# Two layers of a local transformer: weights in buffers that live through both layers, loaded one stage earlier, with the feed-forward weights split on VectorE inside the attention turns

**Trace summary.** How to read it: one execution, slowest core, us unless ns; L and a number is a source line. 1 busy time by engine, 2 the same in 40 slices (tenths; PEclk the granted TensorE clock), 3 DMA queues, 4 the chain that set the end, 5 groups by cost and what they waited for, 6 DMA issues and landing times. The chain is left out here.

```text
span 3565.8 us, 69629 instructions
## 1 busy us (share of the span) xinstructions
PE 3182.1 (89%) x28528; PEld 1695.9 (48%) x28528; DVE 2204.6 (62%) x2722; ACT 1943.0 (54%) x2409; POOL 160.0 (4%) x189
## 2 busy tenths in 40 slices
PE   3999999999999999999999786899959987889978
PEld 2544444344444443444444672121226766657757
DVE  5677777777777777787788652000046665466655
ACT  3465555655556556555565124899925752157622
POOL 0000000000000000000000102000001111021110
PEclk8999999999999999999999798999979998989989
DMA  1000000000000000000000001010010000100000
GB/s 48 8 2 6 3 2 8 2 6 3 2 6 3 2 8 2 6 3 2 2 3 2 27 35 64 27 31 25 24 52 1 1 1 30 52 1 1 1 30 24
DMA packets 23598, 49.34 MB, mean 14 GB/s; under 512 B 5679, under 2 KB 16514, under 8 KB 22146
## 3 DMA queue, kind: packets, MB, share of 16 engines
q1 hardware_dynamic: 23298, 44.97, 3.8%
HBM read 39.10 MB, written 5.83 MB: 13 GB/s over the span
## 5 line engine op out<-in xcount | busy, mean ns | idle before, releaser
L653 ACT ACTIVATE a_probs<-PS 128x1024 f32<-128x1024 f32 x928 | 949.9, 1024 | 672.4 <-PE PS L478 667.5
L491 PE MATMUL PS<-a_probs,a_V 64*64 64x512 f32 x7424 | 971.3, 591 | 42.6 <-DVE a_heads_outT L715 41.3
L748 DVE TENSOR_TENSOR a_prob_sums<-a_prob_sums,a_probs 128x1024 f32<-128x1024 f32 x512 | 627.4, 1225 | 176.2 <-ACT a_probs L653 165.5
L745 DVE SCALAR_TENSOR_TENSOR a_prob_sums<-a_probs,a_valid,a_prob_sums 128x1024 f32<-128x1024 f32 x384 | 481.0, 1253 | 55.4 <-ACT a_probs L653 44.5
L1314 ACT ACTIVATE c_probs<-PS 128x1024 f32<-128x1024 f32 (+1 forms) x416 | 381.1, 1114 | 44.5 <-PE PS L1257 41.7
L478 PE MATMUL PS<-a_Q_hi,a_K_hi 64*64 64x512 f16 x3712 | 377.4, 382 | 6.5 <-ACT a_probs L653 3.9
L491 PEld LDWEIGHTS PS<-a_probs,a_V 64*64 64x64 f32 x7424 | 280.2, 133 | 210.4 <-issue 66.6
L478 PE MATMUL PS<-a_Q_lo,a_K_hi 64*64 64x512 f16 x3712 | 375.9, 379 | 0.2 <-issue 0.2
L478 PE MATMUL PS<-a_Q_hi,a_K_lo 64*64 64x512 f16 x3712 | 374.4, 379 | 0.0
L478 PEld LDWEIGHTS PS<-a_Q_hi,a_K_hi 64*64 64x64 f16 x3712 | 115.9, 107 | 291.5 <-issue 286.5
L1267 PE MATMUL PS<-c_probs,c_Vh 128*32 128x512 f32 (+1 forms) x1664 | 224.0, 611 | 6.1 <-ACT c_probs L1314 5.3
(11 more groups left out here) (301 smaller groups left out, 4095.1 us busy)
## 6 DMA issues: line engine op xcount, KB each, us to landing
c_Qop<-q_part SPq DMA_DIRECT2D x96, 64.0 KB, 2.2
c_Kop<-k_part SPq DMA_DIRECT2D x96, 50.0 KB, 2.0
d_tables<-in_rotary_dram SPq DMA_DIRECT2D x2, 1792.0 KB, 11.7
d_wqkv<-in_l1f_wqkv_dram SPq DMA_DIRECT2D x2, 1536.0 KB, 8.0
f_w<-in_l1f_w_dram SPq DMA_DIRECT2D x2, 1536.0 KB, 6.0
X<-in_x_dram SPq DMA_DIRECT2D x1, 2048.0 KB, 8.1
out_dram<-X SPq DMA_DIRECT2D x4, 512.0 KB, 3.5
c_cT<-in_ctxT_dram SPq DMA_DIRECT2D x1, 1601.0 KB, 6.5
```

The costliest lines, as they stand in the source:

```text
L491: last = nc.tensor.matmul(m.PS[64 * h:64 * h + 64, PVB + g, :], V[e][rows, s, 64 * h:64 * h + 64], probs[n % 4][rows, h * BANK:(h + 1) * B ...
L653: nc.scalar.activation(probs[n % 4][:], m.PS[:, b0:b0 + 2, :].rearrange("p b c -> p (b c)"), ACT.Exp).then_inc(exped, 1)
L745: nc.vector.scalar_tensor_tensor(out=sums, in0=new, scalar=valid[:, s:s + 1], in1=sums, op0=ALU.mult, op1=ALU.add).then_inc(summed, 1)
L748: nc.vector.tensor_tensor(sums, sums, new, ALU.add).then_inc(summed, 1)
```

**Timings so far.**

| | before |
| --- | --- |
| time, median of 3 runs | 3567.71 us (3563.93 to 3572.36) |
| the profiled execution: its own time, its span | 3567.55 us, 3565.8 us |
| busy: TensorE, VectorE, ScalarE, GpSimd | 89%, 62%, 54%, 4% |
| first attention block: first and last instruction | 2636.6 us, 2958.7 us |
| first feed-forward block: shift matmuls begin | 2959.0 us |
| first feed-forward block: ScalarE has moved the first shifted chunk, the second | 2961.4 us, 2963.1 us |
| second attention block begins | 3098.9 us |
| statistics of the first feed-forward chunk, begin to root wanted; of the second | 7.56 us; 2.29 us |
| VectorE idle at the border in front of the LayerNorm statistics | 0.32 us |
| steady turn of attention (2803.0 to 2819.3 us) | 16.3 us |
| busy in 50 us of steady attention (2800 to 2850 us): TensorE, VectorE | 49.28 us, 34.83 us |

**Reference program.**

```python
def _layer(x, wqkv, qs, ksc, wo, lg, lb, w1, b1, w2, b2):
    h = shift_token(x)                       # second half of the columns comes from the token before
    q, k, v = split(h @ wqkv)                # 8 heads of 64
    q, k = rotary_xpos(l2norm(q) * qs, l2norm(k) * ksc)
    x = x + local_attention(q, k, v) @ wo    # windows of 128, each sees itself and the one before
    h = layernorm(shift_token(x)) * lg + lb
    a, g = split(h @ w1 + b1)                # hidden width 682, padded to 6 tiles of 128
    return x + (a * gelu(g)) @ w2 + b2

x = x + tanh(g_ffn[1]) * two_layers(layernorm(x))
```

**Modification.** The weights of a layer (projections, rotary tables, masks, and the high and low parts of the feed-forward weights) get buffers allocated once for both layers. The attention's loads are issued in the block before it: for the first layer in the LayerNorm statistics, for the second in the first feed-forward block. The feed-forward's loads are issued at the start of the attention block. Its two matrices arrive in nine pieces of 128x512 in a ring of three buffers, and VectorE splits one piece at the end of each of the turns 2 to 10, both the high and the low part. GpSimd no longer splits weights. The clearing of semaphores moves from a block of its own into the loading block of an earlier stage. The rotary tables, once loaded in two parts, are loaded in one.

```diff
-    def give_back(self, prefix):
+    def give_back(self, prefix, sp):
         ended = [self.sems.pop(name) for name in list(self.sems) if name.startswith(prefix)]
-        with self.nc.Block() as block:
-            @block.sync
-            def _(sp):
-                for sem in ended:
-                    sp.sem_clear(sem)
+        for sem in ended:
+            sp.sem_clear(sem)
...
+            m.give_back("a_", sp)
...
+RAW, W1_PARTS, W2_PARTS = 3, 6, 3
+SPLIT_AT = range(2, 2 + W1_PARTS + W2_PARTS)
...
+class LayerWeights:
+    def __init__(self, sb):
+        self.wqkv, self.tables, self.scales = sb("wqkv", [P, DK, 3 * INNER]), sb("tables", [P, 2, ST, 2, LD]), sb("scales", [P, 2, 2, LD])
+        self.masks, self.wo = sb("masks", [P, 2, 2 * P]), sb("wo", [P, 4, D])
+        self.w1_hi, self.w1_lo = sb("w1_hi", [P, DK, 2, GT, P]), sb("w1_lo", [P, DK, 2, GT, P])
+        self.w2_hi, self.w2_lo = sb("w2_hi", [P, GT, D]), sb("w2_lo", [P, GT, D])
+        self.raw = [sb(f"raw{i}", [P, BANK]) for i in range(RAW)]
+        self.b1, self.b2, self.aff = sb("b1", [P, 2, GT]), sb("b2", [P, 2, D]), sb("aff", [P, 2, DK])
+def load_attention(sp, wm, t, w, s):
+    sp.dma_start(wm.wqkv[:], w["wqkv"]).then_inc(s["w_in"], 16)
+    sp.dma_start(wm.scales[:], w["scales"].partition_broadcast(P)).then_inc(s["tables_in"], 16)
+    sp.dma_start(wm.tables[:], t["rotary"]).then_inc(s["tables_in"], 16)
+    sp.dma_start(wm.masks[:], t["masks"]).then_inc(s["rest_in"], 16)
+    sp.dma_start(wm.wo[:], w["wo"]).then_inc(s["rest_in"], 16)
+def load_ffn(sp, wm, w, l, s):
+    for dst, src in ((wm.b1, w["b1"]), (wm.b2, w["b2"].partition_broadcast(P)), (wm.aff, w["aff"])):
+        sp.dma_start(dst[:], src).then_inc(s["ffn_in"], 16)
+    for part in range(W1_PARTS + W2_PARTS):
+        if part >= RAW:
+            sp.wait_ge(s["w_split"], l * (W1_PARTS + W2_PARTS) + part - RAW + 1)
+        raw = wm.raw[part % RAW]
+        if part < W1_PARTS:
+            dst, src = raw[:].rearrange("p (k a n) -> p k a n", k=DK, a=2), w["w1"][:, :, :, part, :]
+        else:
+            t = 2 * (part - W1_PARTS)
+            dst, src = raw[:].rearrange("p (t n) -> p t n", t=2), w["w2"][:, t:t + 2, :]
+        sp.dma_start(dst, src).then_inc(s[f"raw{part % RAW}_in"], 16)
+def windowed_attention(nc, m, name, Z, wm, w, l, s):
...
-        wqkv, tables, scales = sb("wqkv", [P, DK, 3 * INNER]), sb("tables", [P, 2, ST, 2, LD]), sb("scales", [P, 2, 2, LD])
-        masks, wo = sb("masks", [P, 2, 2 * P]), sb("wo", [P, 4, D])
+        wqkv, tables, scales, masks, wo = wm.wqkv, wm.tables, wm.scales, wm.masks, wm.wo
...
-                sp.dma_start(scales[:], w["scales"].partition_broadcast(P)).then_inc(s["tables_first"], 16)
-                sp.dma_start(tables[:, :, 0:2], t["rotary"][:, :, 0:2]).then_inc(s["tables_first"], 16)
-                sp.dma_start(wqkv[:], w["wqkv"]).then_inc(s["w_in"], 16)
-                sp.dma_start(tables[:, :, 2:ST], t["rotary"][:, :, 2:ST]).then_inc(s["tables_in"], 16)
-                sp.dma_start(masks[:], t["masks"]).then_inc(s["rest_in"], 16)
-                sp.dma_start(wo[:], w["wo"]).then_inc(s["rest_in"], 16)
+                load_ffn(sp, wm, w, l, s)
...
+                def split_weights(part):
+                    n = l * (W1_PARTS + W2_PARTS) + part + 1
+                    dve.wait_ge(s[f"raw{part % RAW}_in"], 16 * (l * ((W1_PARTS + W2_PARTS) // RAW) + part // RAW + 1))
+                    if part < W1_PARTS:
+                        raw = wm.raw[part % RAW][:].rearrange("p (k a n) -> p k a n", k=DK, a=2)
+                        hi, lo = wm.w1_hi[:, :, :, part, :], wm.w1_lo[:, :, :, part, :]
+                    else:
+                        t = 2 * (part - W1_PARTS)
+                        raw = wm.raw[part % RAW][:].rearrange("p (t n) -> p t n", t=2)
+                        hi, lo = wm.w2_hi[:, t:t + 2, :], wm.w2_lo[:, t:t + 2, :]
+                    take_hi(nc.vector, hi, raw).then_inc(s["w_hi"], 1)
+                    dve.wait_ge(s["w_hi"], n)
+                    take_lo(nc.vector, lo, raw, hi).then_inc(s["w_split"], 1)
...
-                dve.wait_ge(s["tables_first"], 32 * (l + 1))
+                dve.wait_ge(s["tables_in"], 32 * (l + 1))
...
-                        dve.wait_ge(s["tables_in"], 16 * (l + 1))
...
+                    if w in SPLIT_AT:
+                        split_weights(SPLIT_AT.index(w))
...
-                for dst, src in ((w1, "w1"), (aff, "aff"), (b1, "b1")):
-                    sp.dma_start(dst[:], w[src]).then_inc(s["w1_in"], 16)
-                sp.dma_start(w2[:], w["w2"]).then_inc(s["w2_in"], 16)
-                sp.dma_start(b2[:], w["b2"].partition_broadcast(P)).then_inc(s["w2_in"], 16)
+                if after_it:
+                    load_attention(sp, wm, tables, after_it, s)
...
-                copy_first_half(0)
-                copy_first_half(1)
-                pool.wait_ge(s["w1_hi"], l + 1)
-                for t in range(GT):
-                    take_lo(nc.gpsimd, w1_lo[:, :, :, t, :], w1[:, :, :, t, :], w1_hi[:, :, :, t, :]).then_inc(s["w1_split"], 1)
-                pool.wait_ge(s["w2_hi"], l + 1)
-                take_lo(nc.gpsimd, w2_lo[:], w2[:], w2_hi[:]).then_inc(s["w2_split"], 1)
-                for c in range(2, CH):
+                for c in range(CH):
...
-                        pe.wait_ge(s["w1_split"], l * GT + t + 1)
+                        pe.wait_ge(s["w_split"], l * (W1_PARTS + W2_PARTS) + t + 1)
...
-                    pe.wait_ge(s["w2_split"], l + 1)
+                    pe.wait_ge(s["w_split"], (l + 1) * (W1_PARTS + W2_PARTS))
...
-                act.wait_ge(s["w1_in"], 48 * (l + 1))
+                act.wait_ge(s["ffn_in"], 48 * (l + 1))
...
-                dve.wait_ge(s["w1_in"], 48 * (l + 1))
-                take_hi(nc.vector, w1_hi[:], w1[:]).then_inc(s["w1_hi"], 1)
                 statistics(0)
                 stage(0)
-                dve.wait_ge(s["w2_in"], 32 * (l + 1))
-                take_hi(nc.vector, w2_hi[:], w2[:]).then_inc(s["w2_hi"], 1)
...
-    token_statistics(nc, m, "d_ln", m.X, ST)
-    m.give_back("a_")
     s = {n: m.sem(f"d_{n}") for n in ATTENTION_SIGNALS + FFN_SIGNALS}
-    with nc.sbuf_tensor("Z", [P, ST, D], fp32) as Z, nc.sbuf_tensor("shift", [P, 2, P], fp32) as shift:
+    with ExitStack() as own:
+        sb = lambda n, sh: own.enter_context(nc.sbuf_tensor(f"d_{n}", sh, fp32))
+        Z, shift = sb("Z", [P, ST, D]), sb("shift", [P, 2, P])
+        wm = LayerWeights(sb)
+        def loads(sp):
+            load_attention(sp, wm, tables, layers[0], s)
+        token_statistics(nc, m, "d_ln", m.X, ST, loads=loads)
...
-            windowed_attention(nc, m, f"d{l}", Z, tables, w, l, s)
-            shifted_ffn(nc, m, f"f{l}", Z, shift, w, l, s)
+            windowed_attention(nc, m, f"d{l}", Z, wm, w, l, s)
+            after_it = layers[l + 1] if l + 1 < len(layers) else None
+            shifted_ffn(nc, m, f"f{l}", Z, shift, wm, tables, after_it, l, s)
```

More of the change, by code:

```diff
@@ L1385 @@
     "clipped", "inverted", "united", "weighed", "normed", "masked", "maxed", "straightened", "added", "summed",
-    "rotated", "crossed", "w_in", "tables_first", "tables_in", "rest_in", "scaled", "cleared")
-def windowed_attention(nc, m, name, Z, t, w, l, s):
+    "rotated", "crossed", "w_in", "tables_in", "rest_in", "scaled", "cleared")
+class LayerWeights:
[26 more added lines that the diff above has]
+def windowed_attention(nc, m, name, Z, wm, w, l, s):
     base = l * ST
@@ L1774, with shifted_ffn @@
             "h_moved", "h_hi", "h_split")
-FFN_SIGNALS = LN_PARTS + ("up", "acted", "gated", "hid_hi", "hidden_split", "down", "biased", "f_added", "w1_in", "w2_in",
-                          "w1_hi", "w1_split", "w2_hi", "w2_split")
+FFN_SIGNALS = LN_PARTS + ("up", "acted", "gated", "hid_hi", "hidden_split", "down", "biased", "f_added", "ffn_in", "raw0_in",
+                          "raw1_in", "raw2_in", "w_hi", "w_split")
 CH = S // BANK
 SHIFT_BANKS, H_BANK, DOWN_BANK = (6, 5, 6, 6), 6, 4
-def shifted_ffn(nc, m, name, Z, shift, w, l, s):
+def shifted_ffn(nc, m, name, Z, shift, wm, tables, after_it, l, s):
     base = l * CH
@@ L1785, in shifted_ffn @@
         sb = lambda n, sh, d=fp32: own.enter_context(nc.sbuf_tensor(f"{name}_{n}", sh, d))
[L1786 to L1789, removed]
+        w1_hi, w1_lo, w2_hi, w2_lo = wm.w1_hi, wm.w1_lo, wm.w2_hi, wm.w2_lo
+        b1, b2, aff = wm.b1, wm.b2, wm.aff
         shifted = [sb(f"shifted{i}", [P, 4, D]) for i in range(2)]
```

**Forecast.** TensorE was taken to set the pace in steady attention turns (busy 49.3 of 50 us), so gains lie at block starts: 15 + 3 + 23 = 41 us, giving 3527 us, with 3515 to 3541 us to hold it 8 times in 10.

**After the run.**

| | before | after |
| --- | --- | --- |
| time, median | 3565.82 us (4 runs, 3562.77 to 3572.36) | 3522.05 us (4 runs, 3520.38 to 3526.0) |
| profiled execution: its own time, its span | 3567.55 us, 3565.8 us | 3522.89 us, 3521.0 us |
| busy: TensorE, VectorE, ScalarE, GpSimd | 89%, 62%, 54%, 4% | 90%, 63%, 55%, 4% |
| mean granted clock | 0.953 | 0.960 |

What follows compares the result with a forecast made beforehand.

Steps and rivals of the forecast that it cites:

- Attention starts: At the two layers' attention starts TensorE waits 16.9 us for wqkv; about 1 us each remains, so some 15 us go.
- The block that cleared semaphores: Between statistics and Z, the block clearing semaphores costs VectorE 3.3 us idle; a plain border about 0.3, so 3 us go.
- Feed-forward starts: In each layer's feed-forward, first matmul about 11.5 us earlier without wait and cast (6.1) and slowdown (5.3): 23 us.
- The splits behind the turns: Nine splits a layer on VectorE, 1.15 us each, fit its 1.74 us idle at a turn's end and cost nothing.
- the clock: TensorE may start with a lower clock after shorter pauses or not; left inside the range, no size given.
- The strongest way to the slower side: Splits don't fit attention turns, early transfers hold up borders: 18 turns lose over 2.5 us each; near 3575 us; slower 0.02.

**Why the prediction was right.**

**The main cause: the block starts, where TensorE no longer waits for weights to be loaded and prepared.** TensorE reached its first real matmul 38 us earlier over four block starts (7.38 + 11.58 + 7.37 + 11.66 us), of a gain of 43.8 us between the medians, 3565.82 to 3522.05 us. The forecast was 3527 us, from a sum of 15 + 3 + 23 = 41 us; the two traces differ by 41.2 us in the local transformer. That the totals agree to 0.2 us is in part luck: terms of 2 to 5 us that were not in the sum cancelled, as told below.

**Attention starts, forecast 15 us** (TensorE's waits for the projection weights wqkv, less about 1 us each). Measured 14.75 us: TensorE began to project 1.7 and 1.5 us after the block start instead of 9.1 and 8.9. With the attention's loads alone put back to the block start, in an order that brought wqkv in sooner than before, it began at 6.5 us and the kernel took 3534.38 us.

**The block that cleared semaphores, forecast 3 us.** Measured 2.77 us, VectorE's idle time before Z falling from 3.32 to 0.55 us. It was read from the two traces and not tried by itself.

**Feed-forward starts, forecast 23 us** (in each layer 6.1 us of waiting for and casting weights, and 5.3 us by which GpSimd slowed the statistics). Measured 23.24 us, 11.6 us in each layer, and the parts are as forecast, nearly: the statistics begin 6.1 us sooner after the block start, since VectorE has no weights to wait for or to cast; they take 3.0 us instead of 7.6, 4.6 us rather than the forecast 5.3, because ScalarE's table load now ends last ahead of the root; and the split of the first chunk is 0.9 us faster, which the forecast didn't have and which makes up for the 0.7 us that the statistics gave less. That GpSimd was to blame for the slow statistics was tested: with its seven subtractions made to run there again, on parts that nobody waited for, the first matmul came 6.5 us later in each layer and the kernel took 3534.54 us. The Trainium skill, "SBUF — State Buffer", section "Who interferes with whom", says that a VectorE instruction with two SBUF inputs contends with a GpSimd instruction that reads SBUF and that the one that loses waits for the whole of the other. The trace agrees: an addition on four columns, with two inputs in SBUF, took 3.34 us beside a GpSimd instruction of 3.41 us that had started 0.1 us before it, and they ended together. The operation on the mean, with a single input, was held up to 1.18 us too, which that sentence does not cover.

**The splits behind the turns, forecast free.** They are. Eighteen splits of 1.15 us stand where VectorE idled 1.74 us; the steady turn is 16.31 us in both traces. Doing each twice, 2.3 us, left the time at 3521.17 us and TensorE's steady turns at 16.31 us, so the room was even larger than the gap. The place is worth much. With the weights there but split in one go by VectorE at the feed-forward's start, the kernel took 3542.03 us, 20 us more, so fetching ahead without splitting ahead, in that order, would have lost nearly half of the gain. An order in which VectorE splits at the start only what the first matmuls need, and the rest behind the statistics, was not tried.

**What the sum did not hold, and how it evened out.** The forecast left the clock to its range. Two terms of the traces belong there. The rest of the feed-forward blocks got 2.5 and 2.4 us shorter with the same matmuls. The windows of the kernel before, then after, show why (busy us of TensorE, weight loads, VectorE, ScalarE, GpSimd, then granted clock, transfer share, GB/s); the first two of each begin near the first weight matmul, the last two lie around a pause of 2.1 us between the last two groups of matmuls:

```profile
2983.00:2988.00 5.00, 4.57 (x11) 3.60 (x12) 4.05 (x18) 2.17 (x3) 0.00 (x0) 0.50 0.00 0
2988.00:2993.00 5.00, 5.00 (x22) 4.04 (x21) 3.14 (x6) 0.69 (x1) 0.00 (x0) 0.94 0.00 0
3084.00:3089.00 5.00, 2.92 (x16) 2.47 (x15) 1.90 (x4) 0.18 (x1) 0.00 (x0) 0.86 0.00 0
3089.00:3094.00 5.00, 5.00 (x37) 5.00 (x36) 0.99 (x2) 0.00 (x0) 0.00 (x0) 0.80 0.00 0
```

```profile
2958.00:2963.00 5.00, 4.70 (x14) 3.77 (x15) 4.11 (x19) 2.17 (x3) 0.00 (x0) 0.66 0.33 134
2963.00:2968.00 5.00, 5.00 (x23) 4.00 (x23) 3.56 (x6) 1.38 (x2) 0.00 (x0) 1.00 0.00 0
3055.00:3060.00 5.00, 3.67 (x16) 2.63 (x14) 3.17 (x7) 0.92 (x2) 0.00 (x0) 1.00 0.00 0
3060.00:3065.00 5.00, 4.25 (x36) 4.28 (x37) 0.65 (x1) 0.00 (x0) 0.00 (x0) 1.00 0.00 0
```

Before, the first matmuls ran at the lower level of 1.2 GHz (0.50) for some 5 us, and the level fell again after the short pause near the block's end. After, the full 2.4 GHz is back after some 3 us and stays. The length of the start does not decide it alone: with GpSimd's subtractions back it was 19.3 us, with VectorE's splits there 20.1 us, and the rest took 113.2 us in the one and 115.9 us in the other. And with the attention's loads put back, two starts of 12.9 us were followed by 113.1 us and by 115.0 us; in the second the level fell again behind the pause. So this gain came with the shorter starts in nearly all traces but is not sure. What decides it stays open.

The second term went the other way. The second attention block lost 4.3 us: 0.7 us before its steady turns, where the clock comes up, and 3.6 us in its last 55 us, where the turns run out and the granted clock falls and rises. These are windows of the same part, 40 to 50 us and 30 to 40 us before the feed-forward begins, in the kernel before and then after:

```profile
3366.50:3376.50 10.00, 7.75 (x35) 6.08 (x34) 5.46 (x7) 6.41 (x13) 0.00 (x0) 0.66 0.00 0
3376.50:3386.50 10.00, 7.44 (x60) 6.39 (x60) 6.01 (x8) 3.25 (x8) 0.00 (x0) 1.00 0.01 2
```

```profile
3335.80:3345.80 10.00, 9.76 (x58) 8.63 (x60) 2.62 (x6) 4.25 (x8) 0.00 (x0) 0.78 0.00 0
3345.80:3355.80 10.00, 7.44 (x36) 5.57 (x35) 5.29 (x6) 4.86 (x11) 0.00 (x0) 0.74 0.01 2
```

The one spent these 20 us at a mean of 0.83, the other at 0.76, with more such stretches behind. Over the twelve attention blocks in the six traces (of both kernels and of the four variants tried) the part behind the first projection took 306.6 us once, 308.0 to 308.5 us four times, and 312.7 to 313.4 us seven times, with no splits, with splits and with doubled ones. The mean granted clock of the last 53 us goes with it in all twelve: 0.90 in the shortest, 0.87 in the four, 0.77 in the seven. So the splits are not to blame. Whether the early loads are is not settled: in the second layer the four traces with early loads all took 312.7 to 313.0 us and the two with late ones 308.5 and 306.6 us, but in the first layer the two with late loads took 313.0 and 313.3 us and those with early ones 308.0 to 308.2 us three times and 313.4 us once. If it is they, they would act through the moment at which the clock changes, since the steady turns are alike; that is argued and not shown. The Trainium skill, "TensorE: Matmul & The Clock Gate", section "Part 1: The HAM clock gate (the "warmup" mystery)", describes two states of the clock, 1.2 and 2.4 GHz, and says that the lower is the default which activity releases and that the moment of the change varies between runs. The traces agree: their clock records hold only 0.5 and 1.0, and the same matmuls got three patterns.

The strongest way to the slower side, splits that delay the rest of VectorE's turn and knock on through 18 turns for about 3575 us, did not come about: eighteen doubled splits cost nothing that was measured.

**What to carry to other kernels.**

When a stage begins with a wait for its weights and their preparation, read in the previous stage's steady turn where the engine that would prepare them idles, and put the work there in pieces that fit; give the result a home that outlives both stages. Fetching alone is half of it: with the weights present but all split by VectorE at the stage's start, 20 of the 43.8 us were gone. Keep GpSimd instructions with long SBUF reads away from VectorE's chains of tiny operations, since each of these can take as long as the GpSimd instruction beside it.

**What was not expected of the hardware.**

A 128x4 VectorE addition took 3.34 us beside a 128x1536 GpSimd subtraction of 3.41 us, 20 times its own length. And an attention block behind its first projection took from 306.6 to 313.4 us, mostly by its tail, where TensorE has the same matmuls each time and only the pattern of the granted clock was seen to differ (mean 0.77 to 0.90 over the last 53 us); within one execution too (308.54 us in the second layer and 313.31 us in the first, in the kernel before): 5 us, more than some of the terms of the forecast.
